# Attention operands stored once per part and stacked by the loads, with the residual bias added in the attention stage

### What does this kernel compute?

```python
# layer 0, "plain": queries are x_h times a matrix per head, keys are x_h itself
xw  = einsum('bhtd,hde->bhte', x_h, w_att_val)
att = softmax(einsum('bhte,bhse->bhts', xw, x_h) / sqrt(8))
o   = einsum('bhts,bhsd->bhtd', att, x @ wv_w.T + wv_b)
x   = x + o @ out_w.T + out_b
# layer 0, second attention, "causal": q and k with rotary positions, keys from a latent of 64; no output bias
...
# layer 1, "cosine": q and k are normalized per head and scaled
q, k, v = split(layernorm(x) @ Wqkv);  q = rms_norm(q, q_scale);  k = rms_norm(k, k_scale)
x   = x + softmax(q @ k.T * 8 ** -0.5) @ v @ Wproj + bproj
```

### What does the change do?

The parts of q and k lie in the order high, middle, lowest of q, then lowest, middle, high of k, and are stored once each, in one transfer. The tensor in DRAM has 6 rows per batch where it had 12. The attention stage puts the stacks of 6 together with six loads for each half of the partitions (three rows, two rows and one row, for q and for k), for both units of a batch at once, with one semaphore per batch; with the two loads of v, 14 loads bring a batch. GpSimd's bias add moves from the projection into the attention stage, once per batch, and VectorE's addition of the output waits for it. The diff:

```diff
@@ -172,10 +172,16 @@
             x_turned = sb("xT", [W, 2, T])
             xT = [x_turned[:, u % 2, :] for u in range(RING)]
         rest = sb("rest", [P, 2, NQ, T])
-        parts = sb("parts", [P, RING, NQ, 3, T], bf16)
+        parts = sb("parts", [P, RING, 3 * NQ, T], bf16)
         if has_v:
             vt = sb("vt", [P, RING, TT, H, VW])
             v_ready, v_taken = sem("v_ready"), sem("v_taken")
+        def part(u, i):
+
+            if keys:
+                return parts[:, u, 2 - i:3 - i, :]
+            return parts[:, u, i:6 - i:5 - 2 * i, :] if NQ == 2 else parts[:, u, i:i + 1, :]
+
         turn = [ps(f"turn{u}", [P, 512]) for u in range(2)]
         weights_in, cleared = sem("weights_in"), sem("cleared")
         normed = sem("normed")
@@ -188,11 +194,8 @@
 
 
 
-        Q_COPIES = ((0, 3, 0, True), (3, 2, 1, True))
-        COPIES = (Q_COPIES + ((5, 1, 2, False),) if queries else
-                  ((6, 3, 0, False), (9, 2, 0, False), (11, 1, 0, False)) if keys else
-                  Q_COPIES + ((5, 4, 2, False), (9, 2, 3, False), (11, 1, 3, False)))
-        STORES = len(COPIES) + has_v
+        FIRST_PART = 3 if keys else 0
+        STORES = 1 + has_v
         ordered = sem("ordered")
 
         if plain or rope:
@@ -267,13 +270,9 @@
                     sp.dma_start(m.v_dram[bass.ds(b, 1), :, :, :].rearrange("o p t c -> (o p) t c"),
                                  vt[:, u, :, :, :].rearrange("p t h c -> p t (h c)")).then_inc(stored[u], 16)
                 sp.wait_ge(low, b + 1)
-                all_parts = parts[:, u, :, :, :].rearrange("p n k t -> p (n k) t")
-                for row, count, part, repeated in COPIES:
-                    dst = m.qk_dram[bass.ds(b, 1), row:row + count, :, :, :, :]\
-                        .rearrange("o r d x p t -> (o d x p) r t")
-                    some = (all_parts[:, part:part + 1, :].broadcast_to([P, count, T]) if repeated else
-                            all_parts[:, part:part + count, :])
-                    sp.dma_start(dst, some).then_inc(stored[u], 16)
+                dst = m.qk_dram[bass.ds(b, 1), FIRST_PART:FIRST_PART + 3 * NQ, :, :, :, :]\
+                    .rearrange("o r d x p t -> (o d x p) r t")
+                sp.dma_start(dst, parts[:, u, :, :]).then_inc(stored[u], 16)
 
             steps(sp, lambda j, u: run(store, j, u, -LAG))
             for u in range(RING):
@@ -293,24 +292,15 @@
                 pool.wait_ge(multiplied, b * 2 + 2)
                 nc.gpsimd.tensor_tensor(qk[:, u, 0, :], a1[:, u % 2, :], a2[:, u % 2, :], ALU.add).then_inc(qk_ready, 1)
 
-            def add_bias(j, u):
-
-                pool.wait_ge(normed, (j * RING + u) * TT + TT)
-                two = m.x[:, bass.ds(j * (RING * TT) + u * TT, TT), :]
-                bias = (m.out_bias if plain else m.proj_bias)[:, :]
-                nc.gpsimd.tensor_tensor(two, two, bias.unsqueeze(1).broadcast_to([P, TT, D]), ALU.add)
-
             def lowest(j, u):
                 b = j * RING + u
                 pool.wait_ge(middle, b + 1)
-                nc.gpsimd.tensor_tensor(parts[:, u, :, 2, :], rest[:, u % 2, :, :], parts[:, u, :, 1, :],
+                nc.gpsimd.tensor_tensor(part(u, 2), rest[:, u % 2, :, :], part(u, 1),
                                         ALU.subtract).then_inc(low, 1)
 
             def step(j, u):
                 if rope:
                     run(rotated, j, u, 0)
-                else:
-                    run(add_bias, j, u, 0)
                 run(lowest, j, u, -LAG)
             steps(pool, step)
 
@@ -417,7 +407,7 @@
                 dve.wait_ge(high, b + 1)
                 if past(b - 1):
                     dve.wait_ge(low, b - 1)
-                nc.vector.tensor_tensor(rest[:, u % 2, :, :], qk[:, u, :, :], parts[:, u, :, 0, :],
+                nc.vector.tensor_tensor(rest[:, u % 2, :, :], qk[:, u, :, :], part(u, 0),
                                         ALU.subtract).then_inc(left, 1)
 
             dve.wait_ge(weights_in, 16 * N_LOADS)
@@ -585,11 +575,11 @@
                     act.wait_ge(qk_ready, b + 1)
                 if past(j):
                     act.wait_ge(stored[u], j * (STORES * 16))
-                nc.scalar.activation(parts[:, u, :, 0, :], qk[:, u, :, :], ACT.Copy).then_inc(high, 1)
+                nc.scalar.activation(part(u, 0), qk[:, u, :, :], ACT.Copy).then_inc(high, 1)
 
             def split_middle(j, u):
                 act.wait_ge(left, j * RING + u + 1)
-                nc.scalar.activation(parts[:, u, :, 1, :], rest[:, u % 2, :, :], ACT.Copy).then_inc(middle, 1)
+                nc.scalar.activation(part(u, 1), rest[:, u % 2, :, :], ACT.Copy).then_inc(middle, 1)
 
             take(0, 0)
             if cosine:
@@ -619,7 +609,6 @@
     causal = kind == "causal"
     RING = 8
     BATCHES = RING // 2
-    LEAD = 5
     QUAD = 4
     SW = T + (P if causal else T)
     with ExitStack() as ctx:
@@ -645,7 +634,7 @@
         exp_ring = [ps(f"exp{i}", [P, 2, 512]) for i in range(2)]
 
         w_in = sem("w_in")
-        stack_in = [sem(f"stack_in{k}") for k in range(RING)]
+        stack_in = [sem(f"stack_in{g}") for g in range(BATCHES)]
         mrow_in = [sem(f"mrow_in{k}") for k in range(RING)]
         s_ready, s_read, met = sem("s_ready"), sem("s_read"), sem("met")
         zeroed, halved = sem("zeroed"), sem("halved")
@@ -655,8 +644,10 @@
         t_ready, inverted, t_read = sem("t_ready"), sem("inverted"), sem("t_read")
         ot_ready, ot_out = sem("ot_ready"), sem("ot_out")
         proj_ready, added = sem("proj_ready"), sem("added")
-        masked = sem("masked")
-        STACK_DMAS, MROW_DMAS = 5, 2
+        masked, biased = sem("masked"), sem("biased")
+        bias = None if causal else m.out_bias if m.serial == 1 else m.proj_bias
+        PIECES = ((qst, 0, 0, 3), (qst, 0, 3, 2), (qst, 0, 5, 1), (kst, 3, 0, 3), (kst, 4, 3, 2), (kst, 5, 5, 1))
+        STACK_DMAS, MROW_DMAS = 2 * len(PIECES) + 2, 2
         clears = m.serial == 1
         if clears:
             EMPTY = SLOTS // (UNITS // 4) // P
@@ -699,15 +690,16 @@
 
             def load(j, k):
 
-                b, p0 = j * BATCHES + k // 2, UP * (k % 2)
+                b, g = j * BATCHES + k // 2, k // 2
                 for x in range(2):
-                    for st, r0 in ((qst, 0), (kst, 6)):
-                        rows = m.qk_dram[bass.ds(b, 1), r0:r0 + 6, :, x, p0:p0 + UP, :]\
-                            .rearrange("o r d p t -> (o r d) p t")
-                        sp.dma_start(st[HALF * x:HALF * x + ROWS, k, :, :], rows).then_inc(stack_in[k], 16)
-                h0 = (H // 2) * (k % 2)
-                v = m.v_dram[bass.ds(b, 1), :, :, h0 * VW:(h0 + H // 2) * VW].rearrange("o p t c -> (o p) t c")
-                sp.dma_start(vst[:, k, :, :, :].rearrange("p t h c -> p t (h c)"), v).then_inc(stack_in[k], 16)
+                    for st, part, row, count in PIECES:
+                        src = m.qk_dram[bass.ds(b, 1), part:part + count, :, x, :, :].rearrange("o r d p t -> (o r d) (p t)")
+                        r0 = HALF * x + row * HD
+                        sp.dma_start(st[r0:r0 + count * HD, k:k + 2, :, :].rearrange("c k p t -> c (k p t)"), src)                            .then_inc(stack_in[g], 16)
+                for y in range(2):
+                    h0 = (H // 2) * y
+                    v = m.v_dram[bass.ds(b, 1), :, :, h0 * VW:(h0 + H // 2) * VW].rearrange("o p t c -> (o p) t c")
+                    sp.dma_start(vst[:, k + y, :, :, :].rearrange("p t h c -> p t (h c)"), v).then_inc(stack_in[g], 16)
 
             def bring_max(j, k):
 
@@ -726,7 +718,7 @@
                 sp.dma_start(view[bass.ds(n, 1), :, :].rearrange("o p c -> (o p) c"),
                              empty[:, :, :].rearrange("p k d -> p (k d)")).then_inc(emptied, 16)
 
-            for k in range(LEAD):
+            for k in range(0, 6, 2):
                 load(0, k)
             bring_max(0, 0)
 
@@ -734,10 +726,10 @@
                 s = j * RING + k
                 if has_unit(j, k, 1):
                     bring_max(j + (k + 1) // RING, (k + 1) % RING)
-                if has_unit(j, k, LEAD):
-                    if past(s - 2):
-                        sp.wait_ge(pv_done, s * 2 - 4)
-                    load(j + (k + LEAD) // RING, (k + LEAD) % RING)
+                if k % 2 and has_unit(j, k, 5):
+                    if past(s - 1):
+                        sp.wait_ge(pv_done, s * 2 - 2)
+                    load(j + (k + 5) // RING, (k + 5) % RING)
                 if clears and k % 4 == 3:
                     clear_slots(j * (RING // 4) + k // 4)
             steps(sp, step)
@@ -750,7 +742,7 @@
 
                 u = j * RING + k
                 if p == 0:
-                    pe.wait_ge(stack_in[k], (j + 1) * (STACK_DMAS * 16))
+                    pe.wait_ge(stack_in[k // 2], (j + 1) * (STACK_DMAS * 16))
                 place = max_ring[max_place(k, p)]
                 for t in range(TT):
```

(10 more changed lines are left out.)

### What does the profiler show before the change?

How to read it: one execution, slowest core, us unless ns; L and a number is a source line. 1 busy time by engine, 2 the same in 40 slices (tenths; PEclk the granted TensorE clock), 3 DMA queues, 4 the chain that set the end, 5 groups by cost and what they waited for, 6 DMA issues and landing times. The chain is left out here.

```text
span 2422.3 us, 58271 instructions
## 1 busy us (share of the span) xinstructions
PE 1782.1 (74%) x18220; PEld 1159.1 (48%) x18220; DVE 1604.6 (66%) x3058; ACT 1334.2 (55%) x2447; POOL 792.8 (33%) x1492
## 2 busy tenths in 40 slices
PE   3749989985589688888855099366499998852897
PEld 2424444444467455555534088233244444441786
DVE  6549899987856477777744023599699999753232
ACT  3538888883323366666631044277488888820343
POOL 5510000002423355555536544233100000036354
PEclk9569999998955699999965599777699999955899
DMA  6853333322434322222202367366522222132442
GB/s 186 265 174 113 104 114 101 112 82 79 136 99 142 116 78 75 73 76 72 70 17 77 121 220 238 96 200 198 151 84 81 79 79 79 49 118 77 135 118 56
DMA packets 350458, 274.96 MB, mean 114 GB/s; under 512 B 86707, under 2 KB 299599, under 8 KB 350336
## 3 DMA queue, kind: packets, MB, share of 16 engines
q1 hardware_dynamic: 339008, 248.40, 34.3%
q0 software_dynamic: 11328, 25.04, 3.0%
HBM read 142.03 MB, written 132.47 MB: 113 GB/s over the span
## 5 line engine op out<-in xcount | busy, mean ns | idle before, releaser
L937 DVE TENSOR_REDUCE plain_neg<-plain_max 128x4 f32<-128x1024 f32 x512 | 607.2, 1219 | 87.6 <-PE plain_max L763 85.2
L1046 ACT ACTIVATE plain_prob<-plain_exp 128x1024 f32<-128x1024 f32 x512 | 509.9, 1022 | 49.4 <-PE plain_exp L823 43.1
L937 DVE TENSOR_REDUCE causal_neg<-causal_max 128x6 f32<-128x768 f32 x256 | 238.4, 953 | 85.8 <-PE causal_max L770 84.5
L835 PE MATMUL plain_exp<-plain_prob,plain_vst 128*9 128x256 f32 x4096 | 270.8, 382 | 31.2 <-ACT plain_prob L1046 31.0
L1007 POOL TENSOR_TENSOR plain_msp<-plain_neg,plain_nil 128x16 bf16<-128x16 f32 x128 | 28.2, 220 | 707.5 <-DVE plain_neg L937 707.5
L763 PE MATMUL plain_max<-kept_kst,kept_qst 48*128 48x256 bf16 x2048 | 192.9, 278 | 88.5 <-DVE plain_neg L937 50.5
L1046 ACT ACTIVATE causal_prob<-causal_exp 128x768 f32<-128x768 f32 x256 | 203.6, 810 | 37.1 <-PE causal_exp L823 32.3
L823 PE MATMUL plain_exp<-kept_qst,kept_kst 50*128 50x256 bf16 x2048 | 200.1, 273 | 3.7 <-DMA kept_qst<-plain_mrow 2.4
L1016 POOL TENSOR_SCALAR_AFFINE_SELECT causal_prob<-causal_prob 128x512 f32<-128x512 f32 x256 | 162.4, 634 | 0.0
L835 PE MATMUL causal_exp<-causal_prob,causal_vst 128*9 128x256 f32 (+1 forms) x2048 | 109.2, 331 | 65.7 <-POOL causal_prob L1016 61.6
L835 PEld LDWEIGHTS plain_exp<-plain_prob,plain_vst 128*9 128x9 f32 x4096 | 87.1, 90 | 145.2 <-ACT plain_prob L1046 64.8
(11 more groups left out here) (306 smaller groups left out, 3936.5 us busy)
## 6 DMA issues: line engine op xcount, KB each, us to landing
kept_qst<-qk_stacks SPq DMA_DIRECT2D x384, 96.0 KB, 2.4
kept_kst<-qk_stacks SPq DMA_DIRECT2D x384, 96.0 KB, 2.4
e_wx<-w_experts SPq DMA_DIRECT2D x35, 514.5 KB, 3.8
slots<-plain_empty SPq DMA_DIRECT2D x16, 645.0 KB, 3.3
e_tok<-slots SPq DMA_DIRECT2D x40, 258.0 KB, 2.9
plain_vst<-v_rows SPq DMA_DIRECT2D x128, 72.0 KB, 2.4
e_tok<-places SPq DMA_DIRECT2D x35, 258.0 KB, 2.9
qk_stacks<-plain_parts SPq DMA_DIRECT2D x64, 128.0 KB
```

What stands on the lines that cost most here:

```text
L835: i = nc.tensor.matmul(place[32 * g:32 * g + VW, q0:T], vst[:, k, kt, h, :], prob[:, h // 2, h % 2, T * kt:T * kt + T - q0], start=kt == 0 ...
L937: nc.vector.tensor_reduce(neg[:, k % 2, :, :, p].rearrange("p t x -> p x t"), scores, AX.X, ALU.max, negate=True).then_inc(s_read, 1)
L1046: nc.scalar.activation(prob[:, p, :, 0:SW], exp_ring[(0, 0, 1, 1)[p]][:, :, 0:SW], ACT.Exp, scale=SCALE)\
```

### How fast was the old version?

| what | before |
|---|---|
| median of 3 runs | 2427.78 us (2424.1 to 2428.68) |
| profiled execution, its span | 2425.17 us, 2422.3 us |
| busy share of the span: PE, DVE, ACT, POOL | 74%, 66%, 55%, 33% |
| DMA | 350458 packets, 274.96 MB, mean 114 GB/s |
| loads of stacks | 768 (384 of q, 384 of k), 96.0 KB each |
| loads of v in the two plain attentions | 128, 72.0 KB each |
| stores of q and k, per batch of the plain projection | 192, 128, 256, 128 and 64 KB |

### What did the forecast say?

The prediction took stores to bound the plain projection and VectorE the cosine one. Its terms, -27 (plain), -11 (cosine), +5 (starts) and +2 (bias adds), gave -31 us: 2397 us, range 2378 to 2414.

### Faster or slower?

The kernel now needs 4.3% more time.

The kernel became slower: 2530.41 us, median of 3 runs (2529.03 to 2534.22), against 2427.78 us before; the ratio is 1.0431, with a 95% interval of 1.041 to 1.0451. The profiled execution has a span of 2528.4 us where it was 2422.3 us.

What follows compares the result with a forecast made beforehand.

Steps and rivals of the forecast that it cites:

- In steady state the loads are hidden as before: Attention stages: once started, a batch's loads were to stay hidden, with no cost counted.
- The way to slower that the prediction named: Attention: 14 loads in one burst hold up row-maximum transfers, 1 us in each of 96 batches, 2490 us; slower 0.08.
- the sum: Whole kernel: -27 - 11 + 5 + 2 = -31 us.
- The plain projection was to save 27 us: Plain projection: halved q and k stores save 26 us over 32 batches, and less to drain makes 27 us.
- the stores set its pace: Plain projection: stores of q and k parts bound it; 1.5 us of each 3.5 us batch was VectorE's wait.
- The pace of 2.7 us a batch: Plain projection: expected time per batch after the change, down from 3.5 us.
- TensorE's half clock: Plain projection: TensorE, 72% busy at half clock, was counted at 2.5 us a batch.
- counted at 2.0 us a batch: Plain projection: VectorE's work per batch, above DMA's expected 1.8 us and below TensorE's 2.5 us.
- The cosine projection was to save 11 us: Cosine projection, bound by VectorE: moving GpSimd's bias add away returns about 0.35 us per batch, 11 us.
- the 0.35 us that were counted: Cosine projection: saving per batch when VectorE's normalize, 920 ns against 528 ns in the plain one, stops waiting for GpSimd.
- Longer starts and bias adds: Attention stages: waiting for a whole batch at the start costs 5 us over three stages, bias adds on GpSimd 2 us.
- 1.8 us more had been counted: Start of each attention stage: waiting for a batch's 912 KB instead of a unit's 456 KB, at 259 GB/s.

### Why was the prediction wrong?

The main cause of the slowdown is SyncE's issue time. In the attention stage SyncE issues both the loads of the next operands and the small transfers that bring each unit's row maxima to the second score pass. The change made one burst of 14 loads per batch out of two groups of five. SyncE needed 6.9 us for the burst; a unit, which is half a batch, took 5.8 us before. So the row maxima of the next unit, ready on ScalarE, were issued 3.0 us late in the batch read from the trace, and TensorE stood still for 2.14 us. Over the whole execution it waited 119.5 us for row maxima in the plain attentions and 39.3 us in the causal one, where it had waited 2.4 and 2.0 us before. With the same loads in two bursts of seven the kernel took 2399.16 us instead of 2530.41 us. With the bytes of q and k in each load cut to an eighth, but 14 issues left, it stayed at 2528.5 us.

Point by point:

- "In steady state the loads are hidden as before" is the step that failed. The prediction counted the loads in bytes and in their landing, but not in time on the queue that issues them. The attention stretches became 75.2, 25.1 and 50.9 us longer. The trace of before had the price: a load of 96 KB took 0.32 us of SyncE and the next began 0.50 us after it, and one of v took 0.63 us. By those rows 14 issues take about 7.3 us (12 x 0.50 us + 2 x 0.63 us), more than a unit's 5.8 us.
- The Trainium skill, "DMA: Bandwidth & Descriptors", in "Issuing engines are not separate DMA queues", says that a sequencer's time to initiate a DMA is usually small relative to the DMA itself. For one load the trace agrees: before, a load of 96 KB took 0.32 us to issue and 2.4 us (median) from its issue to its landing. It does not carry over to 14 loads in a row on one engine: their issues added up to 6.9 us, and the transfers of the row maxima behind them were issued only after the last.
- The way to slower that the prediction named, that the 14 loads in one burst hold up the row maxima, is what happened. It was given 1 us in each of 96 batches; "slower" had a chance of 0.08, and the sum held nothing for it. Measured by the span with two bursts of seven (2397.0 us against 2528.4 us) it is 131 us, 1.4 us a batch.
- The plain projection was to save 27 us, and saved 29.9 us. The reading that the stores set its pace was right: with the old stores back, and the bias add still moved, its stretch was 113.5 us again, against 84.0 us with the new ones and 113.9 us before. Whether it was the bytes of these stores, as the forecast counted, or their number (five issues a batch, now one) was not parted. The pace of 2.7 us a batch came out near by luck in part, since another engine sets it than was counted. TensorE's half clock, which the sum kept at 2.5 us a batch, did not stay: before, the granted clock had fallen to 0.54 between 50 and 75 us, where the stores held the stage back; after, it was 1.00 there, and VectorE, counted at 2.0 us a batch, is the busiest engine, 22.5 of 25 us, at 2.6 us a batch (79.6 us between the first and the last of 32 stores).
- The cosine projection was to save 11 us because VectorE's normalize no longer meets GpSimd's bias add. It saved 12.6 us, and 10.2 us with the old stores, by the bias add alone. The Trainium skill, "GPSIMD Engine Reference", in "Specifications", lists GpSimd's SBUF interfaces as shared with VectorE, with contention for those VectorE instructions that run in a 2-port mode or read two inputs from SBUF. The trace agrees, as VectorE's normalize was slower beside more work of GpSimd: it took 920 ns on average between 1575 and 1725 us before, and after, between 1650 and 1780 us, with one GpSimd operation less per batch, 729 ns. Two normalizes a batch make 0.38 us of that, close to the 0.35 us that were counted.
- Longer starts and bias adds were to cost 7 us. With two bursts of seven, where hardly any row maxima wait, the three attention stretches are still 5.7, 6.3 and 7.1 us longer than before, 19 us. In the first attention the way from the first load to the first score matmul grew from 4.4 us (148.7 to 153.1) to 8.7 us (118.4 to 127.1), where 1.8 us more had been counted: again the bytes were priced and not the issues (the 14 loads of the first batch were issued from 118.4 to 124.4 us). How the rest of the 19 us is made up was not parted.

The first attention lost 75.2 us and the third 50.9 us, though TensorE waited alike for the row maxima, 60.1 and 59.4 us. The difference goes with TensorE's clock. These windows run from the first load of a stack to the first store of queries (first attention) and from the last store of q and k to the end of the attention (third), before and then after:

```profile
148.70:571.20 422.50, 359.10 (x4704) 185.04 (x4704) 359.12 (x461) 328.55 (x491) 31.26 (x134) 0.96 0.32 99
...
1718.20:2125.00 406.80, 352.21 (x4672) 179.38 (x4672) 347.12 (x414) 324.14 (x481) 28.38 (x129) 0.97 0.27 77
```

```profile
118.40:616.10 497.70, 391.85 (x4704) 196.73 (x4704) 359.43 (x461) 329.97 (x491) 51.77 (x166) 0.88 0.30 84
...
1773.40:2231.00 457.60, 357.64 (x4672) 180.56 (x4672) 347.89 (x416) 323.45 (x481) 48.95 (x162) 0.96 0.27 68
```

In the first attention the same 4704 matmuls were busy 32.7 us longer, at a mean granted clock of 0.88 of 2.4 GHz instead of 0.96; in the third 5.4 us longer, at 0.96 instead of 0.97. With two bursts of seven the first attention had 359.6 us at 0.95 again, so the fall came with the burst that TensorE waits for. Why the clock fell in the first attention and hardly in the third, at equal waits, stays open.

### What carries over to other kernels?

Count the time of the issuing queue for each period of the loop, by the issue durations and gaps in its timeline, and compare the longest uninterrupted run of issues with the time in which that queue owes something small and urgent; bytes and DMA busy share do not show it. When a change trades fewer bytes for more transfers, spread the issues between the urgent ones: here the same 14 loads cost 131 us more in one burst than in two. Read the price of a transfer twice, once where it moves and once where it is issued.

### What did the runs show that was not expected?

The issue of a load of q or k took about the same whatever its size: 0.30 and 0.32 us (medians of the loads of k and of q) over 32, 64 and 96 KB after the change, 0.32 to 0.33 us for 96 KB before it and for 192 KB with six loads per batch. A load of v, 72 KB, took 0.61 us.

Before the change, SyncE may have set the pace of the plain projection too, by issuing. Between 60 and 130 us the profile has no wait of SyncE; the six stores of a batch (one of v, five of q and k) filled 3.1 us of the 3.5 us from 76.75 to 80.26 us:

```profile
76.75 0.34 SPq L267 DMA_DIRECT2D v_rows<-plain_vt  x1
77.27 2.73 SPq L276 DMA_DIRECT2D qk_stacks<-plain_parts  x5
80.26 0.34 SPq L267 DMA_DIRECT2D v_rows<-plain_vt  x1
```

The DMA engines were 88% busy there as well, and no run changes the number of stores and keeps their bytes, so which of the two held the stage back is not shown.

When the stores no longer held the plain projection back, VectorE's subtraction for the split met GpSimd's: in one batch GpSimd's ran from 74.70 to 75.98 us and VectorE's from 75.18 to 76.54 us. VectorE's took 1306 ns on average where it had taken 691 ns, and GpSimd's 1269 ns where it had taken 1152 ns, as these groups of instructions between 50 and 110 us after show (busy us, mean ns):

```profile
L410 DVE TENSOR_TENSOR plain_rest<-plain_qk,plain_parts 128x512 f32<-128x512 f32 x24 | 31.3, 1306 | 7.3 <-ACT plain_parts L578 7.3
L298 POOL TENSOR_TENSOR plain_parts<-plain_rest,plain_parts 128x512 bf16<-128x512 f32 x24 | 30.5, 1269 | 30.9 <-ACT plain_parts L582 30.9
```
